# Experts' tables on chip, the first weights loaded under the scatter, two scatters in flight, and the projections' weights and transposes rearranged

## The chip, the core and the metric

The kernel runs on one core of a Trainium2 chip. TensorE (PE) multiplies matrices and transposes, VectorE (DVE) and ScalarE (ACT) work element by element, GpSimd (POOL) runs the scatters, and SyncE (SP) issues most DMAs. The metric is the device time of one execution in microseconds (us); the time before is 4079.79 us, the median of 3 runs (4078.11 to 4089.42).

## The reference

Two layers over 4096 tokens of width 256, everything in float32:

```
xn = layernorm(x)
s  = L0_attn(xn)                      # agent attention: one vector agv, a softmax per token
e  = argmax(xn @ centroids.T)         # 8 experts, one per token
h  = relu((xhat * ln_g[e] + ln_b[e]) @ w1[e].T + b1[e])       # 256 -> 1024
y  = xn + h @ w2[e].T + b2[e]                                  # 1024 -> 256
x  = x + s * silu(a * y + (1 - a) * xn),  a = sigmoid(xn @ centroids.T)[e]
xn = layernorm(x)
s  = L1_attn(xn)                      # 16 heads of 16, causal, alibi
g  = silu(L1_ffn(xn))                 # product keys: top 16 of 16384 rows, 8 heads
x  = x + s * g
```

## The kernel before

The program is a row of blocks; every engine has finished its part of a block before the next one starts. The change touches three of them.

`l0_route` finds each token's expert, counts tokens per expert, and gives each token a place in `sorted_x`, where the tokens of one expert stand together, padded to tiles of 128. With 8 experts that is ET = 39 tiles. SP first writes blank rows over all of `sorted_x` (in DMAs of BLANK tiles each); POOL then scatters the 32 tiles of rows with indirect DMAs. Beside it PE, DVE and ACT compute the layer-0 attention, a long chain of small products, to the block's end. The expert of each tile stands in `tile_expert`.

`l0_experts` goes through the 39 tiles. For tile j, SP issues on its one DMA queue: the 128 sorted rows `xs`; then it reads the tile's expert number into a register (`value_load`) and issues the expert's table of scales and biases `tab` (6 KB), the output bias `b2` (128 KB, one row sent to 128 partitions), `w1` and `w2` (1 MB each). All four are counted on one semaphore `w_in`, one for each of 4 buffers. A buffer is free when the second product of the tile four before is summed (`down`) and its bias added (`copied`). PE's order is: first product of j+1, transposes of j+2 (`turn`), second product of j. DVE's order in step j is: relu(j+1), shift(j+2), residual(j-1), normalise(j-2), unit(j-3), gate_input(j). `shift` turns the transposed tile into `xe`, the first product's operand, with the scales of `tab`; it waits for the whole of `w_in`, the weights too. `gate_input` adds `b2` and gives `copied`. POOL scatters each finished tile into `rows1`, one at a time: each waits until the one before has landed (`stored`).

`l1_project` loads the 4096 normalised rows back (8 DMAs of 512 KB), and behind them on the same SP queue the weights `wv`, `wkq`, their biases and the attention's constants, all on one semaphore `w_in`. PE transposes the first two groups of rows and waits for all of `w_in`; then it computes values for 8 groups with the remaining transposes in between, and then 32 steps of key and query projection (`steps`, two products with 512 columns each). ACT adds the bias, DVE splits each into two halves in float16, SP stores them to `kq16` in 8 batches of 4 steps. After batch 4, SP issues the 16 loads of the first pair of heads (`load_pair`), then batches 5 to 7. The first step of batch 7 reuses a buffer that batch 5's store must have left. Last come the lookup's transposes: 8 groups of scaled rows (`unite` on ACT between the steps, `turn_unit` on PE, `take_unit` on DVE and ACT, stores to `xgT` by SP).

Then follow the attention over 8 pairs of heads, and the product-key lookup, which the change does not touch.

Of the kernel before, what the change touches and what calls it, by code (L numbers as in the profile page):

```python
# [25 lines left out]
BLANK, L0_GROUPS = 8, 4  # L26
# [214 lines left out]
def l0_route(nc, mem, d, m):  # L241
# [29 lines left out]
    sig_in, sig_out = mem.sem("sigmoid_in"), mem.sem("sigmoid_out")  # L271
    chain = mem.sem("route_chain")
    with nc.Block() as block:
        @block.vector
        def _(vec):
# [40 lines left out]
            ch.link(nc.vector.tensor_copy(m.tile_expert[0:1, :], tile_e[0:1, :]))  # L316
            ch.link(nc.vector.tensor_tensor(scan[:, :, :], scan[:, :, :], tot[:, :, :], ALU.subtract))
# [103 lines left out]
        @block.sync  # L421
        def _(sp):
            for k in range(0, ET, BLANK):
                n = min(BLANK, ET - k)
                sp.dma_start(d["sorted_x"][k * P:(k + n) * P, :].rearrange("(p r) c -> p r c", p=P),
                             m.blank[:, 0:n, :]).then_inc(blanked, 16)
            sp.wait_ge(blanked, 16 * BLANKS)

# [12 lines left out]
def l0_experts(nc, mem, d, m):  # L441
# [6 lines left out]
    w1 = [t.sb(f"w1{b}", [P, CC, F]) for b in range(B)]  # L448
    w2 = [t.sb(f"w2{b}", [P, FC, C]) for b in range(B)]
    tab = [t.sb(f"tab{b}", [P, TABLE]) for b in range(B)]  # L450
    b2 = [t.sb(f"b2{b}", [P, C]) for b in range(B)]
# [11 lines left out]
    w_in = [mem.sem(f"expert_in{b}") for b in range(B)]  # L463
    stored = mem.sem("x1_rows_stored")
# [10 lines left out]
    LOADS = 4  # L475
# [3 lines left out]
    with nc.Block() as block:  # L479
        @block.sync  # L480
        def _(sp):
            for j in range(ET):
# [62 lines left out]
        def _(vec):  # L545
            ch = Chain(vec, chain)

            def shift(j):
                vec.wait_ge(turned, j + 1)
                vec.wait_ge(w_in[j % B], 16 * LOADS * (j // B + 1))  # L550
# [13 lines left out]
            def gate_input(j):  # L564
                vec.wait_ge(down, j + 1)
                nc.vector.tensor_tensor(y[j % 3][:, :], ps_y[j % 2][:, 0:C], b2[j % B][:, :], ALU.add).then_inc(copied, 1)
# [4 lines left out]
            def residual(j):  # L571
                out = rows[j % S]
                vec.wait_ge(gated, j + 1)
                if j >= S:
                    vec.wait_ge(stored, 16 * (j - S + 1))
# [25 lines left out]
            ch.wait()  # L601
            shift(0)
# [17 lines left out]
        def _(act):  # L620
            def relu(j):
                act.wait_ge(up_a, j + 1)
# [29 lines left out]
        def _(pool):  # L652
            for j in range(ET):
# [4 lines left out]
                if j:  # L658
                    pool.wait_ge(stored, 16 * j)
# [4 lines left out]
                ).then_inc(stored, 16)  # L664
            pool.wait_ge(stored, 16 * ET)
# [35 lines left out]
def load_pair(sp, d, m, p, u):  # L701

    heads = d["kq16"].rearrange("w s (h e) n -> w s h e n", e=HD)
    ka, qa = m.ka[u], m.qa[u]
    for hd in range(2):
        r0 = hd * ROWS
        h = bass.ds(2 * p + hd, 1)
        for which, dst, order in ((0, ka, (0, 1, 0)), (1, qa, (0, 0, 1))):
            for half, r in zip(order, (0, HD, LO)):
                sp.dma_start(dst[r0 + r:r0 + r + HD, :], heads[which, half, h, :, :]  # L710
                             ).then_inc(m.pair_loaded[u].sem, 16)
        sp.dma_start(ka[r0 + SPEC:r0 + LO, :], d["kspec"][h, :, :]).then_inc(m.pair_loaded[u].sem, 16)
        sp.dma_start(qa[r0 + SPEC:r0 + LO, :], d["qspec"]).then_inc(m.pair_loaded[u].sem, 16)


def l1_project(nc, mem, d, m):
# [17 lines left out]
    w_in, summed, added = mem.sem("wv_in"), mem.sem("v_summed"), mem.sem("v_added")  # L734
# [5 lines left out]
    W_LOADS = 6 + len(m.attn_loads)  # L740
    with nc.Block() as block:
        @block.sync
        def _(sp):
            for g in range(TG):
                sp.dma_start(m.held[:, 4 * g:4 * g + 4, :], kept_rows[:, 4 * g:4 * g + 4, C:2 * C]).then_inc(m.rows_in[g], 16)
            sp.dma_start(wv[:, :, :], d["wv"].rearrange("(k p) c -> p k c", p=P)).then_inc(w_in, 16)
            sp.dma_start(bv[:, :], d["bv"].broadcast_to([P, C])).then_inc(w_in, 16)
            for w in range(2):
                sp.dma_start(wkq[:, w, :, :], d["wkq"][w].rearrange("(k p) c -> p k c", p=P)).then_inc(w_in, 16)
            sp.dma_start(bkq[:, :, :], d["bkq"]).then_inc(w_in, 16)  # L750
            sp.dma_start(m.gamma[:, :], d["gamma"]).then_inc(w_in, 16)
            for dst, src in m.attn_loads:
                sp.dma_start(dst, src).then_inc(w_in, 16)
            sp.dma_start(m.factor[:, :, :], kept_rows[:, :, FACTOR:KEPT]).then_inc(factors_in, 16)
            for n in range(0, len(steps), BATCH):
# [5 lines left out]
                if n == len(steps) // 2:  # L761
                    sp.wait_ge(kept[0], 16 * len(steps) // BATCH // 4)
                    sp.wait_ge(kept[1], 16 * len(steps) // BATCH // 4)
                    load_pair(sp, d, m, 0, 0)
            for g in range(TG):
                for c in range(CC):
                    sp.wait_ge(*copied(g, c, 1))
                    sp.dma_start(d["xgT"][:, c, g * QB:(g + 1) * QB], m.xgT[g % 2][:, c, :]).then_inc(m.xg_kept[g % 2], 16)
            sp.wait_ge(w_in, 16 * W_LOADS)
# [4 lines left out]
        def _(pool):  # L774
# [9 lines left out]
            for hd in range(2):  # L784
# [4 lines left out]
                for mask, w in ((m.below_one, P), (m.below_masked, QB)):  # L789
                    nc.gpsimd.affine_select(out=mask[r, :, :], in_=mask[r, :, :], compare_op=ALU.is_ge, fill=0.0,  # L790
                                            base=w - P - 1, pattern=[[ROWS, 2], [-1, w]],
                                            channel_multiplier=1).then_inc(added, 1)

        @block.tensor
        def _(pe):
# [37 lines left out]
            pe.wait_ge(w_in, 16 * W_LOADS)  # L833
# [5 lines left out]
            for n, (w, c, q) in enumerate(steps):  # L839
                if n < 4:  # L840
# [7 lines left out]
            for g in range(TG):  # L848
                turn_unit(g)
# [13 lines left out]
        def _(act):  # L863
# [5 lines left out]

            for g in range(TG):  # L870
# [1190 lines left out]
```

## Time and profile before

| | |
|---|---|
| median of 3 runs | 4079.79 us |
| the profiled execution, its span | 4083.82 us, 4082.0 us |
| mean granted TensorE clock | 0.951 |
| PE, DVE, ACT busy | 3677.6, 3276.3, 2205.8 us |
| layer 0 up to the experts | 0 to 161.5 us |
| experts | 161.5 to 514.9 us |
| projections | 514.9 to 649.4 us |
| attention, lookup | 649.4 to 4082.0 us |

Times of rows are us from the span's start. PE is busy for nine tenths of the span, but the share means little: each stage has its own limit. In the timeline a row is start, duration, engine, line, operation, output and inputs, count, and in brackets how long the engine had been idle and what ended the idle time.

### The profile page before, as it was taken

The numbers are of one execution on the slowest core, as the hardware profiler recorded it, in microseconds if no ns is written. First come the engines' busy times: TensorE is split into PE (matmuls) and PEld (weight loads), VectorE is DVE, ScalarE is ACT, GpSimd is POOL, SyncE is SP. The second block draws the span as 40 slices with busy tenths as digits, with TensorE's granted clock in tenths as the row PEclk, the third lists the DMA queues.
The fourth block names the chain that finished last, engine by engine and source line by source line (L and its number), as shares of the span: only waits on it lengthen the run. The fifth ranks groups of instructions, "written<-read, shape, count | busy, mean of one in ns | idle before, by whom it ended". The sixth has DMA issues, their size and how long they took to land. (4 is left out here: it accounts for less than half of the span.)

```text
span 4082.0 us, 91813 instructions
## 1 busy us (share of the span) xinstructions
PE 3677.6 (90%) x36043; PEld 2375.4 (58%) x36043; DVE 3276.3 (80%) x11000; ACT 2205.8 (54%) x2509; POOL 190.6 (5%) x278
## 2 busy tenths in 40 slices
PE   5899787999999999999999974999999999999989
PEld 4688653333333334333333354877787887777778
DVE  4165546888888888888888629999999999999994
ACT  2055522787878787878787823333443443443442
POOL 0311100000000000000000000000000000000000
PEclk8699986999999999999999987999999999999999
DMA  4599634101010101010100030000000000000000
GB/s 158 218 337 335 253 111 102 43 1 19 2 19 2 19 1 19 1 19 1 19 1 1 1 131 10 14 13 13 13 13 13 13 13 13 14 17 13 13 12 12
DMA packets 94471, 206.18 MB, mean 51 GB/s; under 512 B 19984, under 2 KB 66192, under 8 KB 81616
## 3 DMA queue, kind: packets, MB, share of 16 engines
q1 hardware_dynamic: 86720, 171.40, 13.6%
q0 software_dynamic: 7216, 22.96, 1.5%
q10 hardware_dynamic: 288, 8.39, 0.5%
q8 instruction: 172, 2.82, 0.3%
q14 instruction: 75, 0.61, 0.1%
HBM read 152.67 MB, written 50.03 MB: 50 GB/s over the span
## 5 line engine op out<-in xcount | busy, mean ns | idle before, releaser
L1111 DVE TENSOR_REDUCE mxc<-sq 128x1 f32<-128x512 f32 (+3 forms) x2304 | 1397.8, 642 | 239.0 <-PE sq L1166 141.5
L1033 ACT ACTIVATE pT<-st,abias_pair 128x1024 f32<-128x1024 f32 (+1 forms) x1152 | 1222.9, 1067 | 342.3 <-PE st L1184 199.7
L1166 PE MATMUL sq<-ka,qa 54*128 54x512 f16 (+3 forms) x2304 | 826.7, 377 | 26.2 <-DVE mxc L1111 19.1
L1184 PE MATMUL st<-qa,ka 54*128 54x512 f16 (+1 forms) x2304 | 784.3, 373 | 21.4 <-ACT pT L1033 20.5
L1211 PE MATMUL o<-pT,vpair 128*32 128x256 f32 x8704 | 697.4, 392 | 3.3 <-ACT o_sb L1049 2.8
L1184 PEld LDWEIGHTS st<-qa,ka 54*128 54x128 f16 x2304 | 202.7, 93 | 581.5 <-issue 449.5
L1656 PE MATMUL ps_up<-arena,G 128*128 128x256 f32 x2048 | 482.7, 399 | 25.1 <-DVE G L1847 25.1
L1605 PE MATMUL ps_down<-xh_t,arena 128*128 128x128 f32 x4096 | 471.9, 276 | 5.6 <-ACT G L1683 5.6
L1605 PEld LDWEIGHTS ps_down<-xh_t,arena 128*128 128x128 f32 x4096 | 466.0, 192 | 14.0 <-ACT G L1683 11.5
L1656 PEld LDWEIGHTS ps_up<-arena,G 128*128 128x128 f32 x2048 | 409.2, 201 | 89.0 <-DVE G L1847 28.4
L1712 ACT ACT_TABLE_LOAD x32 | 41.1, 1283 | 511.6 <-PE ps_up L1656 511.5
L1211 PEld LDWEIGHTS o<-pT,vpair 128*32 128x32 f32 x8704 | 172.5, 108 | 238.9 <-issue 224.0
L1166 PEld LDWEIGHTS sq<-ka,qa 54*128 54x128 f16 x2304 | 208.7, 93 | 167.7 <-DVE mxc L1111 124.4
L1593 PEld LDWEIGHTS ps_pick<-B,A 128*128 128x128 f16 x8192 | 220.1, 96 | 134.4 <-DVE G L1847 129.1
L1861 DVE TENSOR_TENSOR A<-rowX,iota 128x4096 f16<-128x4096 f16 x128 | 284.5, 2284 | 0.0
L1593 PE MATMUL ps_pick<-B,A 128*128 128x32 f16 x8192 | 236.5, 177 | 53.1 <-DVE G L1847 46.2
L1683 ACT ACTIVATE G<-ps_down 128x512 f32<-128x512 f32 x256 | 150.2, 597 | 243.7 <-PE ps_down L1605 243.2
L1847 DVE TENSOR_TENSOR G<-ps_pick,G 128x512 f32<-128x512 f32 x256 | 174.6, 682 | 26.6 <-PE ps_pick L1593 25.8
L517 PE MATMUL ps_h<-xe,w 128*128 128x128 f32 x1248 | 150.9, 280 | 36.6 <-DVE xe L552 36.3
L517 PEld LDWEIGHTS ps_h<-xe,w 128*128 128x128 f32 x1248 | 145.7, 195 | 48.7 <-DMA w<-in_w 43.8
L1189 PE MATMUL st<-below_masked,from_one 64*128 64x128 bf16 (+1 forms) x1024 | 152.0, 244 | 0.0
L1582 PE MATMUL ps_sims<-wk,xs_t 128*128 128x512 f32 x256 | 142.5, 664 | 10.4 <-DMA xs_t<-xgT 10.4
(264 smaller groups left out, 4387.7 us busy)
## 6 DMA issues: line engine op xcount, KB each, us to landing
w<-in_w SPq DMA_DIRECT2D x78, 1024.0 KB, 9.3
xs<-sorted_x SPq DMA_DIRECT2D x39, 258.0 KB, 10.8
sorted_x<-blank SPq DMA_DIRECT2D x4, 2064.0 KB, 15.3
kq<-halves SPq DMA_DIRECT2D x8, 1024.0 KB, 4.1
ka<-kq SPq DMA_DIRECT2D x48, 128.0 KB
qa<-kq SPq DMA_DIRECT2D x48, 128.0 KB
b<-in_b SPq DMA_DIRECT2D x39, 128.0 KB, 6.0
rows<-in_x SPq DMA_DIRECT2D x4, 1024.0 KB, 9.1
```

The lines of the kernel that those rows point to most:

```text
L517: last = mm(ps_h[j % 2][:, f // 4, (f % 4) * P:(f % 4 + 1) * P], w1[j % B][:, c, f * P:(f + 1) * P], xe[j % 2][:, c, :], start=(c == 0), s ...
L1033: nc.scalar.activation(pT[s % 4][:, :, q0:], st[:, s % 2, :, q0:], ACT.Exp, bias=abias[u][:, hd, kt:kt + 1]).then_inc(c_exp.sem, 1)
L1111: nc.vector.tensor_reduce(mxc[b % 2][:, hd, a, k:k + 1], sq[:, n % 2, 0:w], AXX, ALU.max).then_inc(c_max.sem, 1)
L1166: last = mm(sq[:, n % 2, 0:w], m.qa[uu][used, q:q + P], m.ka[uu][used, k * QB:k * QB + w], start=True, stop=(k < b))
L1184: last = mm(st[:, s % 2, j, q0:], m.ka[u][used, kt * P:(kt + 1) * P], m.qa[u][used, b * QB + q0:(b + 1) * QB], start=True, stop=(r < 0))
L1189: last = mm(st[:, s % 2, j, q0:q0 + w], m.from_one[half, y, :], m.below_masked[half, y, QB - w:], start=False, stop=(y == 1))
L1211: last = mm(o4[r:r + 32, lo:hi], m.vpair[u][:, GK * g + j, hd, :], pT[(s + hd) % 4][:, j, lo:hi], start=(g == 0 and part == 0), stop=(g == ...
L1593: last = mm(ps_p[g % 2][:, j, :], A[:, k, :], B[:, half, k, :], start=(half == 0), stop=(half == 1))
L1605: last = mm(ps_h[g % 2][:, j, :], m.down[:, c, g * HB + j, :], xh[:, c, :], start=(c == 0), stop=(c == CC - 1))
L1656: last = mm(ps_o[:, 0:C], G[:, j, :], m.up[:, j, :], start=(j == 0), stop=(j == JJ - 1))
L1847: v.tensor_tensor(part, ps_p[g % 2][:, :, :].rearrange("p t j -> p j t"), part, ALU.mult).then_inc(c_w.sem, 1)
L1861: last = v.tensor_tensor(A[:, k:k + P // 4, :].rearrange("p t (g r) -> p t g r", r=RL), rowX[:, k:k + P // 4, :].unsqueeze(2).broadcast_to ...
```

## The change

- Tables: all 8 experts' `tab` are loaded once in `l0_route` (`m.tables`), all of `b2` once at the start of `l0_experts` (1 MB over 128 partitions). DVE reads the tile's expert number into a register of its own and copies the expert's 12 columns (`choose`), and `gate_input` reads `b2` at that register. `shift` waits for `chosen` and no longer for the weights; SP waits for `down` alone before it reloads a buffer.
- First weights: tile 0's `w1` and `w2` are loaded in `l0_route`, behind the blanks, as soon as the first tile's expert is known. Blanks are written in 10 DMAs in place of 5.
- Scatters of finished tiles: two under way, on two semaphores in turn.
- Projections: the weights go on ACT's DMA queue with semaphores of their own (`wv_in`, `wkq_in`), the constants on `attn_in`; the lookup's transposes stand between the projection steps; their stores are issued by POOL; the first pair's loads are cut in two, the second half behind batch 5.

```diff
+            sp.dma_start(m.tables[:, :, :], d["table"]).then_inc(tables_in, 16)
+            sp.wait_ge(named, 1)
+            e = sp.value_load(m.tile_expert[0:1, 0:1], min_val=0, max_val=E - 1)
+            sp.dma_start(m.w1[:, :, :], d["w1"][bass.ds(e, 1), :, :, :]).then_inc(m.first_weights_in, 16)
+            sp.dma_start(m.w2[:, :, :], d["w2"][bass.ds(e, 1), :, :, :]).then_inc(m.first_weights_in, 16)
             sp.wait_ge(blanked, 16 * BLANKS)
...
+                if j == 0:
+                    sp.dma_start(b2[:, :, :].rearrange("p e c -> p (e c)"),
+                                 d["b2"].rearrange("(o e) c -> o (e c)", o=1).broadcast_to([P, E * C])).then_inc(b2_in, 16)
+                    continue
                 if j >= B:
                     sp.wait_ge(down, j - B + 1)
-                    sp.wait_ge(copied, j - B + 1)
                 e = sp.value_load(m.tile_expert[0:1, j:j + 1], min_val=0, max_val=E - 1)
-                sp.dma_start(tab[b][:, :], d["table"][bass.ds(e, 1), :, :]).then_inc(w_in[b], 16)
-                sp.dma_start(b2[b][:, :], d["b2"][bass.ds(e, 1), :].broadcast_to([P, C])).then_inc(w_in[b], 16)
...
+            def choose(j):
+                if j >= B:
+                    vec.wait_ge(relu_a, j - B + 1)
+                expert[j] = vec.value_load(m.tile_expert[0:1, j:j + 1], min_val=0, max_val=E - 1)
+                nc.vector.tensor_copy(tab[j % B][:, :], m.tables[:, bass.ds(expert[j], 1), :].rearrange("p o k -> p (o k)")
+                                      ).then_inc(chosen, 1)
             def shift(j):
                 vec.wait_ge(turned, j + 1)
-                vec.wait_ge(w_in[j % B], 16 * LOADS * (j // B + 1))
+                vec.wait_ge(chosen, j + 1)
...
                 if j + 2 < ET:
+                    choose(j + 2)
                     shift(j + 2)
...
-                if j:
-                    pool.wait_ge(stored, 16 * j)
+                if j >= 2:
+                    pool.wait_ge(*landed(j - 2))
...
                 if n == len(steps) // 2:
...
-                    load_pair(sp, d, m, 0, 0)
+                    load_head(sp, d, m, 0, 0, 0)
+                elif n == len(steps) // 2 + BATCH:
+                    load_head(sp, d, m, 0, 0, 1)
...
+            for g in range(TG):
+                for c in range(CC):
+                    pool.wait_ge(*copied(g, c, 1))
+                    pool.dma_start(d["xgT"][:, c, g * QB:(g + 1) * QB], m.xgT[g % 2][:, c, :]).then_inc(m.xg_kept[g % 2], 16)
...
-            pe.wait_ge(w_in, 16 * W_LOADS)
+            pe.wait_ge(wv_in, 16 * 2)
...
-            for g in range(TG):
-                turn_unit(g)
+                if n - 3 in unit_at:
+                    turn_unit(unit_at.index(n - 3))
...
+            act.dma_start(wv[:, :, :], d["wv"].rearrange("(k p) c -> p k c", p=P)).then_inc(wv_in, 16)
+            act.dma_start(bv[:, :], d["bv"].broadcast_to([P, C])).then_inc(wv_in, 16)
+            for w in range(2):
+                act.dma_start(wkq[:, w, :, :], d["wkq"][w].rearrange("(k p) c -> p k c", p=P)).then_inc(wkq_in, 16)
```

Here `unit_at` is 2, 5, 8, ... 23: ACT scales group g behind step 3g+2, PE turns it behind step 3g+5, DVE and ACT take it behind step 3g+6.

## Rows read from the trace of the kernel before

**Rows 1.** Windows: us, busy of PE, PEld, DVE, ACT, POOL, clock, DMA share, GB/s

```profile
245.00:485.00 240.00, 217.50 (x1462) 197.24 (x1463) 145.51 (x556) 133.35 (x261) 27.80 (x29) 1.00 0.91 331
...
514.90:534.10 19.20, 3.68 (x16) 3.28 (x16) 1.38 (x2) 1.17 (x2) 9.55 (x16) 0.50 1.01 285
...
569.20:624.10 54.90, 54.90 (x130) 24.46 (x129) 32.03 (x57) 30.94 (x58) 0.00 (x0) 1.00 0.52 139
624.10:649.40 25.30, 10.08 (x65) 8.38 (x63) 10.03 (x16) 8.24 (x14) 0.00 (x0) 0.84 0.68 259
```

**Rows 2.** Waits, 205 to 485 us: total us, times, longest

```profile
DVE xe L552 <- DMA w<-in_w: 103.3, 34, 4.1
PEld ps_h L517 <- DMA w<-in_w: 33.9, 24, 2.1
```

**Rows 3.** Timeline, PE: first products of tiles 1, 2, 3 and of tile 38

```profile
182.25 3.81 PE L517 MATMUL ps_h<-xe,w 128*128 128x128 f32 x32 [0.92 <-DVE xe L552]
...
189.57 3.73 PE L517 MATMUL ps_h<-xe,w 128*128 128x128 f32 x32
...
196.81 3.73 PE L517 MATMUL ps_h<-xe,w 128*128 128x128 f32 x32
...
483.62 3.81 PE L517 MATMUL ps_h<-xe,w 128*128 128x128 f32 x32 [0.64 <-DVE xe L552]
```

**Rows 4.** Timeline, 448 to 467 us: one DVE step, and the loads it releases

```profile
448.90 0.73 DVE L552 TENSOR_SCALAR xe<-ps_t,tab 128x128 f32<-128x128 f32 x2 [3.98 <-DMA w<-in_w]
...
452.16 0.40 DVE L566 TENSOR_TENSOR y<-ps_y,b 128x256 f32<-128x256 f32 x1
453.00 1.12 DVE L560 TENSOR_SCALAR h<-ps_h,tab 128x128 f32<-128x128 f32 x4
...
453.37 0.34 SPq L494 DMA_DIRECT2D tab<-in_table  x1
...
465.99 0.73 DVE L552 TENSOR_SCALAR xe<-ps_t,tab 128x128 f32<-128x128 f32 x2 [3.13 <-DMA w<-in_w]
```

**Rows 5.** Timeline, 161 to 183 us: start of the experts

```profile
161.59 0.32 SPq L489 DMA_DIRECT2D xs<-sorted_x  x1
...
164.32 0.69 PE L508 MATMUL ps_t<-ident,xs 128*128 128x128 f32 x2 [3.69 <-DMA xs<-sorted_x]
...
174.49 6.63 PE L517 MATMUL ps_h<-xe,w 128*128 128x128 f32 x32 [9.47 <-DVE xe L552]
```

**Rows 6.** DMA view, 256 to 266 us

```profile
DMA packets 1074, 4.06 MB, mean 406 GB/s; under 512 B 293, under 2 KB 421, under 8 KB 676
```

**Rows 7.** Line views of L494 (tab) and L495 (b2): from issue to landing

```profile
DMA to landing us min/median/max: 1.8/3.3/13.3
...
DMA to landing us min/median/max: 4.9/6.0/13.6
```

**Rows 8.** Line view of L493, SP's register read: ns min/median/max

```profile
L493 SPq TENSOR_LOAD <-tile_expert x39: 263/268/498, 161.9 to 469.7; - x39
```

**Rows 9.** Timeline, 499 to 520 us: the last three scatters

```profile
500.60 0.96 POOL L660 DMA_INDIRECT rows<-x_rows,token_number  x1 [3.20 <-DVE x_rows L591]
...
504.50 0.96 POOL L660 DMA_INDIRECT rows<-x_rows,token_number  x1 [2.94 <-DMA rows<-x_rows,token_number]
508.20 0.96 POOL L660 DMA_INDIRECT rows<-x_rows,token_number  x1 [2.74 <-DMA rows<-x_rows,token_number]
```

**Rows 10.** Timeline, 515 to 535 us: PE at the start of the projections

```profile
519.99 3.68 PE L802 MATMUL ps_kq<-ident,arena 128*128 128x128 f32 x16 [25.66 <-DMA arena<-rows]
...
534.17 1.22 PE L814 MATMUL ps_v<-wv,arena 128*128 128x256 f32 x2 [10.51 <-DMA pick<-in_pick]
```

**Rows 11.** Timeline: a group's 8 transposes, DVE's stall; line view of L759: store to landing

```profile
540.00 1.04 PE L802 MATMUL ps_kq<-ident,arena 128*128 128x128 f32 x8
...
628.61 0.43 DVE L913 CAST halves<-x 128x512 f16<-128x512 f32 x1 [9.05 <-DMA kq<-halves]
...
DMA to landing us min/median/max: 4.0/4.1/13.9
```

More of the change, by code:

```diff
@@ L25 @@
 FACTOR, KEPT = 2 * C, 2 * C + 4
-BLANK, L0_GROUPS = 8, 4
+BLANK, L0_GROUPS = 4, 4
 BLANKS = -(-ET // BLANK)
@@ L462, in l0_experts @@
     xs_in = [mem.sem(f"sorted_rows_in{b}") for b in range(3)]
-    w_in = [mem.sem(f"expert_in{b}") for b in range(B)]
-    stored = mem.sem("x1_rows_stored")
+    w_in = [m.first_weights_in] + [mem.sem(f"expert_in{b}") for b in range(1, B)]
+    stored = [mem.sem(f"x1_rows_stored{b}") for b in range(2)]
+    b2_in, chosen = mem.sem("output_biases_in"), mem.sem("table_chosen")
+    landed = lambda j: (stored[j % 2], 16 * (j // 2 + 1))
     turned, shifted = mem.sem("tile_transposed"), mem.sem("tile_shifted")
@@ L601, in _ @@
             ch.wait()
+            choose(0)
+            choose(1)
             shift(0)
@@ L698, in at, with load_head, load_pair @@
         return i * self.per + (self.credit + k)
-def load_pair(sp, d, m, p, u):
+def load_head(sp, d, m, p, u, hd):
     heads = d["kq16"].rearrange("w s (h e) n -> w s h e n", e=HD)
     ka, qa = m.ka[u], m.qa[u]
-    for hd in range(2):
[L706 to L713, printed above, removed]
+    r0 = hd * ROWS
+    h = bass.ds(2 * p + hd, 1)
+    for which, dst, order in ((0, ka, (0, 1, 0)), (1, qa, (0, 0, 1))):
+        for half, r in zip(order, (0, HD, LO)):
+            sp.dma_start(dst[r0 + r:r0 + r + HD, :], heads[which, half, h, :, :]
+                         ).then_inc(m.pair_loaded[u].sem, 16)
+    sp.dma_start(ka[r0 + SPEC:r0 + LO, :], d["kspec"][h, :, :]).then_inc(m.pair_loaded[u].sem, 16)
+    sp.dma_start(qa[r0 + SPEC:r0 + LO, :], d["qspec"]).then_inc(m.pair_loaded[u].sem, 16)
+def load_pair(sp, d, m, p, u):
+    for hd in range(2):
+        load_head(sp, d, m, p, u, hd)
 def l1_project(nc, mem, d, m):
@@ L739, in l1_project @@
     steps = [(w, c, q) for c in range(CC) for w in range(2) for q in range(NQ)]
-    W_LOADS = 6 + len(m.attn_loads)
+    unit_at = [3 * g + 2 for g in range(TG)]
     with nc.Block() as block:
@@ L763, in _ @@
                     sp.wait_ge(kept[1], 16 * len(steps) // BATCH // 4)
-                    load_pair(sp, d, m, 0, 0)
-            for g in range(TG):
[L766 to L769, printed above, removed]
+                    load_head(sp, d, m, 0, 0, 0)
+                elif n == len(steps) // 2 + BATCH:
+                    load_head(sp, d, m, 0, 0, 1)
+            sp.wait_ge(attn_in, 16 * len(m.attn_loads))
             for b in range(2):
@@ L879, in _ @@
                                      scale=(float(HD) ** -0.5 if w else 1.0)).then_inc(biased, 1)
-                if n % 4 == 3:
-                    if n == 3:
+                if n in unit_at:
+                    if n == unit_at[0]:
                         act.wait_ge(factors_in, 16)
-                    unite(n // 4)
-            for g in range(TG):
-                take_unit(act, lambda o, i, k: nc.scalar.activation(o, i, ACT.Identity, scale=k), g, 1)
+                    unite(unit_at.index(n))
+                if n - 4 in unit_at:
+                    take_unit(act, lambda o, i, k: nc.scalar.activation(o, i, ACT.Identity, scale=k),
+                              unit_at.index(n - 4), 1)
         @block.vector
@@ L916, in _ @@
                                         ALU.subtract).then_inc(split, 1)
-            for g in range(TG):
-                take_unit(vec, lambda o, i, k: nc.vector.tensor_scalar(o, i, k, None, ALU.mult), g, 0)
+                if n - 4 in unit_at:
+                    take_unit(vec, lambda o, i, k: nc.vector.tensor_scalar(o, i, k, None, ALU.mult),
+                              unit_at.index(n - 4), 0)
     t.ctx.close()
@@ L1937, in build @@
         m.place, m.tile_expert = one.sb("place", [P, NT], U32), one.sb("tile_expert", [1, ET], I32)
+        m.tables = one.sb("tables", [P, E, TABLE])
+        m.w1, m.w2 = one.sb("w10", [P, CC, F]), one.sb("w20", [P, FC, C])
+        m.first_weights_in = mem.sem("expert_in0")
         three = Memory(nc, sems)
@@ L2040 @@
         "centT": w["L0_ffn_centroids"].T,
-        "table": table.transpose(1, 0, 2),
+        "table": table,
         "w1": w["L0_ffn_w1"].reshape(e, f, CC, P).transpose(0, 3, 2, 1),
```

46 lines of the change are left out of this document (27 added, 19 removed).

## The prediction

> **What bounds the kernel now.** I read the windows first, to find the stages that the change touches and who is idle in them; then the waits of the long one; then the timeline of single tiles, for the order in which the waits feed each other; then the DMA view, for what the queue could do.
>
> The experts from 245 to 485 us keep PE 217.5 of 240 us busy at clock 1.00 with DMA busy at 0.91 and 331 GB/s [rows 1]: neither is full. What ends the idle time is the weights: 34 times, 103.3 us, DVE's shift waits for them, and 33.9 us of that comes through to PE's first product [rows 2]. The reader should see that the wait is a loop, not a full queue. Shift stands ahead of the bias addition in DVE's order, so late weights make `copied` late: shift starts at 448.90 when the weights of its tile land, the bias addition of two tiles earlier comes at 452.16, and only then, at 453.37, does SP issue the next tile's loads; that tile's shift starts at 465.99 [rows 4]. Two tiles take 17.1 us by this loop. While PE has its data it needs 196.81 - 189.57 = 7.24 us a tile; from tile 1 to tile 38 it takes 483.62 - 182.25 = 301.4 us, or 8.15 us a tile [rows 3].
>
> In the projections PE does 3.68 us of work in the first 19.2 us [rows 1]: it waits 10.51 us for the last constant on the queue [rows 10]. The 32 projection steps are PE's alone (54.90 of 54.90 us), and after them come 25.3 us with PE 10.08 us busy [rows 1], opened by DVE's wait of 9.05 us for a store [rows 11].
>
> **The change, part by part.** All in the profiled execution's times (4083.82 us, 4.0 above the median of the runs).
>
> *Steady tiles.* Shift no longer waits for weights, and SP reloads a buffer at `down`, so three tiles of weights can be ahead. Then the longest of three cycles sets the pace. PE: 7.24. DMA: two of 1024 KB, 258 KB of rows in, 258 KB of rows out, 2.66 MB; at the 406 GB/s that the queue moves while it is kept fed [rows 6], 6.5 us. DVE: from shift's start to the end of relu 453.00 + 1.12 - 448.90 = 5.22 us [rows 4], plus `choose`. Its copy of 12 columns I estimate at 0.15 us, from 0.40 for the bias addition's 256 [rows 4], its two waits at 0.1; its register read is not in the trace on DVE. SP's takes 0.27 us [rows 8]; with register arithmetic around it I estimate 0.75. From below it costs nothing, when the sequencer does it while the relu runs; from above I double it, 1.5. The cycle is 6.2 us (5.5 to 7.0), under 7.24. Behind `choose` on DVE wait shift, residual and gate input: PE needs shift one product and a half later, so the read has cover of about 2 us; without it every 0.1 us above 1.9 costs 3.7 us over 37 tiles. So PE sets 7.24: 37 x 7.24 = 267.9, against 301.4: 33.5 us.
>
> The Trainium skill (DMA: Bandwidth & Descriptors, Bandwidth) says that for HBM to SBUF the HBM side binds at about 358 GB/s for a core; by it 2.66 MB would take 7.4 us, and the pace would be DMA's. The trace does not agree: it shows 406 GB/s over 10 us [rows 6].
>
> *First tile.* Tile 0's rows land and its transposes run from 164.32 to 165.01 [rows 5]; `choose` is done by then (its cover: the 2.7 us until the rows land). Shift 0.73, so the first product starts at 165.9 and not 174.49; at the same cold rate, 6.63 us [rows 5], it ends at 172.5, the transposes and shift of tile 1 bring tile 1's product to 174.1. Its weights must be there: on the queue stand the rows, all of `b2` (1.05 MB), tile 1's rows and 2.1 MB. The `b2` load is not in the trace. From below it goes at 406 GB/s, 2.6 us; from above, a row of 128 KB to 128 partitions needs 4.9 - 1.8 = 3.1 us more than the table ahead of it on the empty queue [rows 7], eight times that is 25 us. It has rows of 8 KB like the weights, so I take 3 us: weights land at 164.3 + 3.0 + 0.7 + 5.2 = 173.2, just in time. Tile 1 starts at 174.1 in place of 182.25 [rows 3]: 8.1 us. At the upper bound it starts at 195 and loses 13.
>
> In the block before, the tables, the register read and the 2.1 MB stand behind the blanks on SP. Nothing waits there for SP; the scatters share the DMA and may end up to 2.1 MB / 406 GB/s = 5 us later, beside the attention chain that runs to the block's end at 161.5. They cost nothing as long as that chain is last. More and smaller blanks move the same bytes: nothing either way.
>
> *Last scatters.* The last three stand at 500.60, 504.50, 508.20, the latter two held by the landing before [rows 9]. With two under way the second goes right behind the first and the third waits for the first, at 504.5: 3.7 us. Inside the loop POOL waits for DVE, so nothing.
>
> *Start of the projections.* PE's transposes run from 519.99 for 3.68 us [rows 10], to 523.7; values then started at 534.17. Now the weights (0.9 MB) share the DMA with 4.2 MB of rows from the start. Without sharing cost PE would go on at 523.7, 10.5 us earlier; if all 0.9 MB went ahead of the second group of rows, at 331 GB/s [rows 1], it would be 2.7 later. I take 2.1: 8.4 us. ACT issues six DMAs first; its own first copy waits for PE's transposes anyway.
>
> The skill's same page (Issuing engines are not separate DMA queues) speaks against this part: queues of several engines run on the same 16 DMA engines and only the issue time is saved. By it the whole 2.7 is lost, 7.8 in place of 8.4; what remains is won by order, since the wait no longer covers the last constant.
>
> *End of the projections.* PE's steps grow by 8 groups of 1.04 [rows 11], 8.3 us: PE is the limit there, so this is paid in full. DVE's 32.03 and ACT's 30.94 us of 54.90 [rows 1] leave room for the takes. POOL, idle there [rows 1], issues 16 stores; at about 1 us, as its scatters take [rows 9], and 12 us between two uses of a buffer, they are covered. DVE's 9.05 us go: batch 5's store has only half the pair's loads ahead and is wanted 8 steps after its own issue. What is late next is the last store: PE ends at 624.1 + 8.3 = 632.4, then ACT and DVE at about 1 us a step each [rows 1], 2.1, store 4.1 [rows 11], change of block 1.5 (an estimate): attention at 640.1 in place of 649.5: 9.4 us.
>
> Sum: 33.5 + 8.1 + 3.7 + 8.4 + 9.4 = 63.1. 4083.82 - 63.1 = 4020.7; from the median, 4016.7. Attention and lookup are the same instructions and I take them as unchanged.
>
> **Rivals.**
> - *The DMA stays the experts' bound.* Each load starts on a drained queue and pays its slow start. For: dips below 331 GB/s pull the mean down although 406 is possible [rows 1, 6]. Against: with three tiles ahead a late start is not on PE's path. At 331 GB/s 2.66 MB take 8.0 us: 37 x 0.8 = 30 us of the gain lost, 4046; halfway, 4032. Chance 0.13.
> - *The one `b2` load is slow.* For: the small one took 3.1 us alone [rows 7]. Tile 1 at 195 costs 21: 4038; halfway 4028. Chance 0.10.
> - *The projections give little*, because units between steps break PE's row or the pair's loads still delay a store: 9.4 becomes 0, 4026. Chance 0.08.
> - *The change doesn't do what it says in the loop*: `down` itself comes late through relu or ACT and the pace stays near 8.15: 4050. Chance 0.03.
> - *Slower: DVE's register read stalls DVE.* Place: `choose` in each tile, with everything of DVE behind it. The other gains, 29.6 us, are used up when a tile takes 8.15 + 29.6/37 = 8.95 us, that is from a read of 3.5 us on, against 0.27 to 0.75 by SP's. At 4.5 us it is 4116. Chance 0.03.
>
> **How the numbers follow.** My forecast has 0.63: 4017, its own range 4005 to 4027. The rivals that stay faster reach 4050; to 4046 at most 0.1 is left out above. Below, attention may drift and the sharing at the projections cost nothing: 4004. Range 4004 to 4046. A measurement here tells about 0.3%, 12 us, from no change. Faster 0.95, same 0.02, slower 0.03.
>
> **What would show it.** After: first products 7.24 us apart from tile 1 to 38, with no wait of shift or PE for weights; tile 1's at about 174; the last scatter about 3.7 us after the one two before it; values at about 10.9 us after the projections' start; no DVE wait for a store; attention 115 to 118 us after the projections' start, before 134.5. A pace above 7.5, or tile 1 after 180, makes the sum wrong, and the DVE row ahead of shift or the DMA view says which rival it is.

## The result, and the profile after

The changed kernel takes 4018.03 us, the median of 4 runs (4014.42 to 4021.9), against 4084.61 of the kernel before in the same comparison: a ratio of 0.9835, 95% interval 0.9809 to 0.986. The prediction was 4017, faster.

| | before | after |
|---|---|---|
| span of the profiled execution, us | 4082.0 | 4017.3 |
| first products, tile 1 to tile 38, us | 301.4 | 268.1 |
| projections' start (first load) to the attention's first product, us | 134.7 | 116.8 |
| attention and lookup, us | 3432.4 | 3430.1 |

The windows of the stages that were changed, with the same columns as [rows 1]; the first goes from tile 1's first product to tile 38's:

```profile
174.50:442.70 268.20, 268.16 (x1851) 252.91 (x1852) 191.93 (x717) 164.66 (x325) 31.62 (x33) 1.00 0.96 358
470.40:479.90 9.50, 3.75 (x17) 3.35 (x18) 1.32 (x2) 0.59 (x1) 8.95 (x16) 0.50 0.87 261
513.90:577.00 63.10, 62.08 (x193) 30.72 (x191) 39.40 (x71) 39.12 (x72) 8.66 (x16) 1.00 0.61 193
577.00:590.00 13.00, 2.68 (x16) 1.50 (x17) 3.26 (x8) 0.17 (x1) 2.52 (x4) 0.66 0.61 206
```

PE now has no idle time between tile 1 and tile 38: 268.16 of 268.20 us. The DMA is busy at 0.96 beside it; whether it had anything to spare is tested below. From PE's last projection step to the attention's first product it took 25.1 us before and takes 11.2 us now (the last window above also holds 2.8 us of the attention).

The waits of the experts' steady stretch, 175 to 442 us (what waited for what; us in all, times, longest), which answer to [rows 2]:

```profile
DVE xe L572 <- PE ps_t L519: 29.5, 37, 0.8
DVE h L580 <- PE ps_h L528: 23.5, 37, 2.2
```

No wait for weights is left, of DVE or of PE; DVE waits for PE, 0.8 us a tile at shift and 0.6 at the relu. PE's first products of tiles 0, 1, 2 and 38, which answer to [rows 3, 5]:

```profile
167.87 5.54 PE L528 MATMUL ps_h<-xe,w 128*128 128x128 f32 x32 [0.91 <-DVE xe L572]
174.54 3.81 PE L528 MATMUL ps_h<-xe,w 128*128 128x128 f32 x32 [0.91 <-DVE xe L572]
181.86 3.73 PE L528 MATMUL ps_h<-xe,w 128*128 128x128 f32 x32
...
442.68 3.73 PE L528 MATMUL ps_h<-xe,w 128*128 128x128 f32 x32
```

(442.68 - 174.54)/37 = 7.247 us a tile; 7.24 was predicted. The experts' block began at 163.38, its first load, and not at 161.59 [rows 5], 1.8 us later. That lies within the spread of executions: in the runs below whose `l0_route` is the same it began at 161.2 to 166.0.

The end of the scatters, which answers to [rows 9]: the second of these goes right behind the first, and the last waits for a landing.

```profile
459.76 0.96 POOL L688 DMA_INDIRECT rows<-x_rows,token_number  x1 [3.26 <-DVE x_rows L615]
461.03 0.96 POOL L688 DMA_INDIRECT rows<-x_rows,token_number  x1 [0.30 <-issue]
463.61 0.96 POOL L688 DMA_INDIRECT rows<-x_rows,token_number  x1 [1.62 <-DMA rows<-x_rows,token_number]
```

The projections: first load, first product of the values, DVE's stall, the last store, and the attention's first loads and product, which answer to [rows 10, 11]:

```profile
470.39 10.28 SPq L780 DMA_DIRECT2D arena<-rows  x8
...
479.88 1.49 PE L846 MATMUL ps_v<-wv,arena 128*128 128x256 f32 x3
...
574.17 0.43 DVE L954 CAST halves<-x 128x512 f16<-128x512 f32 x1 [2.49 <-DMA kq<-halves]
...
578.54 0.39 SPq L788 DMA_DIRECT2D kq<-halves  x1
586.91 1.25 SPq L738 DMA_DIRECT2D ka<-kq  x3
...
587.16 0.26 PE L1208 MATMUL sq<-ka,qa 54*128 54x128 f16 x1 [11.19 <-SPq L776]
```

Values start 9.5 us after the projections' first load (19.3 before), the projection steps at 43.5 (54.5 before), the attention at 116.8 (134.7 before).

The whole difference of the two profiled spans, 64.7 us, by place: steady tiles 33.2; first tile 9.5 from the block's start (20.66 - 11.16), less the 1.8 by which the block began later; scatters 3.6 (from tile 38's product to the projections 31.3, now 27.7); the projections up to their steps 11.0, from there to the attention 6.9; attention and lookup 2.3.

### The profile page after: what moved, and what is told of

It reads as the page before. It is cut to its first block and busy times, and to the rows that moved or that the text cites. A ratio compares the mean times of both kernels' runs of the same rounds, so it can differ in the third digit from the quotient of the medians.

```text
span 4017.3 us, 91830 instructions
## 1 busy us (share of the span) xinstructions
PE 3661.8 (91%) x36043; PEld 2372.1 (59%) x36043; DVE 3287.4 (82%) x11039; ACT 2207.8 (55%) x2509; POOL 199.3 (5%) x294
## 5 line engine op out<-in xcount | busy, mean ns | idle before, releaser
L1208 PE MATMUL sq<-ka,qa 54*128 54x512 f16 (+3 forms) x2304 | 828.0, 377 | 33.2 <-DVE mxc L1153 19.2
L1698 PE MATMUL ps_up<-arena,G 128*128 128x256 f32 x2048 | 476.1, 396 | 25.1 <-DVE G L1889 25.1
L1889 DVE TENSOR_TENSOR G<-ps_pick,G 128x512 f32<-128x512 f32 x256 | 174.6, 682 | 25.1 <-PE ps_pick L1635 24.4
```

The source lines that it names most:

```text
L1208: last = mm(sq[:, n % 2, 0:w], m.qa[uu][used, q:q + P], m.ka[uu][used, k * QB:k * QB + w], start=True, stop=(k < b))
L1698: last = mm(ps_o[:, 0:C], G[:, j, :], m.up[:, j, :], start=(j == 0), stop=(j == JJ - 1))
L1889: v.tensor_tensor(part, ps_p[g % 2][:, :, :].rearrange("p t j -> p j t"), part, ALU.mult).then_inc(c_w.sem, 1)
```

## The experiments

The attention and the lookup, the same instructions in all these kernels but for a wait of SP's that two of them move, took 3421.6 to 3440.9 us in the profiled executions. So medians a few us apart say little here, and small parts are read from positions in the trace, counted from the start of their own block.

### Which edit made the steady tiles faster

**Waits put back, small loads left out.**

```diff
 def shift(j):
     vec.wait_ge(turned, j + 1)
+    vec.wait_ge(w_in[j % B], 16 * LOADS * (j // B + 1))
 ...
     sp.wait_ge(down, j - B + 1)
+    sp.wait_ge(copied, j - B + 1)
```

> The changed kernel with the two waits of the kernel before put back in the experts (DVE's shift waits for the weights of its tile, SP waits for `copied` before it reloads a buffer); the tables and `b2` stay on chip, so each tile still loads 0.13 MB and 256 small rows less than before. Theory A, the loop of waits set the old pace: first products 7.8 to 8.15 us apart, shift waiting for weights again in most tiles, time 4018 + 37 x (0.55 to 0.9) = 4038 to 4051. Theory B, the small loads of each tile (`tab`, `b2`) set it: 7.25 us apart, 4018.

4024.69 us (4017.65 to 4028.74). First products of tiles 1 and 38, and a row of the waits from 175 to 442 us:

```profile
173.69 3.81 PE L529 MATMUL ps_h<-xe,w 128*128 128x128 f32 x32 [2.03 <-DVE xe L574]
...
441.83 3.73 PE L529 MATMUL ps_h<-xe,w 128*128 128x128 f32 x32
```

```profile
DVE xe L574 <- DMA w<-in_w: 41.5, 26, 3.1
```

Shift waits for weights again, 41.5 us, but the tiles stay 7.247 us apart. Theory A, on which the prediction's largest term rested, is refuted in this form: with the tables on chip the old waits cost PE nothing between tile 1 and tile 38. Tile 1 itself comes 12.3 us after the block's first load, against 11.2 in the changed kernel.

**Small loads put back, waits left out.**

```diff
+sp.dma_start(tab2[b][:, :], ...).then_inc(w_in[b], 16)   # read by nobody
+sp.dma_start(b22[b][:, :], ...).then_inc(w_in[b], 16)
 sp.dma_start(w1[b][:, :, :], ...).then_inc(w_in[b], 16)
```

> The changed kernel with the loads of `tab` and `b2` of each tile put back on SP's queue ahead of the weights, into buffers that nobody reads; PE's first product waits for them with the weights, DVE's shift does not. Theory A (loop of waits): PE still has three tiles of weights ahead, 7.25 us apart, 4018 to 4022. Theory B (the small loads): about 8.15 us apart, 4051. Theory C, the DMA binds at the 358 to 359 GB/s that it moves in the changed kernel (busy 0.96): 0.13 MB more in 2.6 MB is 5%, so 7.6 us apart, 4031.

4021.31 us (4017.69 to 4031.15). First products of tiles 1 and 38, and the DMA from 200 to 440 us:

```profile
175.29 3.84 PE L532 MATMUL ps_h<-xe,w 128*128 128x128 f32 x32 [3.32 <-DMA w<-in_w]
...
443.46 3.73 PE L532 MATMUL ps_h<-xe,w 128*128 128x128 f32 x32
```

```profile
DMA packets 26334, 91.41 MB, mean 381 GB/s; under 512 B 7366, under 2 KB 11588, under 8 KB 17842
```

7.248 us apart: theories B and C fall. The queue simply moved 381 GB/s where it moves 359 in the changed kernel over the same stretch, so 359 was what PE asked for and no limit. Only the start is later: tile 1 comes 13.7 us after the block's first load, against 11.2.

**Both put back.** The two diffs above together.

> Both of the last edits together: shift waits for the weights and SP for `copied`, and the loads of `tab` and `b2` stand ahead of the weights again (two scatters under way, first weights and tables on chip as in the changed kernel). Theory D, the loop has a length: 4.5 us from a shift to the issue that it releases plus the time from that issue to the landing of the last weights, per two tiles. Without the small loads that is 4.5 + 8.5 to 9, 6.6 a tile, under PE's 7.25 (no loss); with them their two issues (1.0 to 1.4) and 1.0 to 2.4 us of later landing come on top, 7.7 to 8.2 a tile, time 4018 + 37 x (0.45 to 0.95) = 4035 to 4053. Theory E, the pace of before came from something else (one scatter at a time in the loop, tables read from the weights' buffers): 7.25 here too, 4018 to 4024.

4053.62 us (4050.83 to 4060.35). First products of tiles 1 and 38, and rows of the waits from 175 to 442 us:

```profile
178.45 5.44 PE L533 MATMUL ps_h<-xe,w 128*128 128x128 f32 x32 [4.46 <-DVE xe L578]
...
485.77 3.81 PE L533 MATMUL ps_h<-xe,w 128*128 128x128 f32 x32 [1.20 <-DVE xe L578]
```

```profile
DVE xe L578 <- DMA w<-in_w: 82.4, 27, 5.9
PEld ps_h L533 <- DMA w<-in_w: 34.5, 18, 4.7
PE ps_h L533 <- DVE xe L578: 28.3, 19, 4.5
```

8.306 us a tile, the pace of before and a little more, and a little above theory D's 8.2. Theory D holds in the main: the loop has a length, and only both edits together make it longer than PE's two tiles, 14.5 us. In the run with the waits alone, a turn near the median is this: issue, and the shift that those weights release.

```profile
385.55 0.33 SPq L508 DMA_DIRECT2D w<-in_w  x1
...
395.44 0.73 DVE L574 TENSOR_SCALAR xe<-ps_t,tab 128x128 f32<-128x128 f32 x2 [0.89 <-DMA w<-in_w]
```

9.9 us, plus 4.6 from a shift to the issue that it releases, is 14.5 for two tiles. From 175 us on, the turns that end with a wait for weights (25 of 35) take 13.0 to 16.1 us, median 14.6, so on the mean the loop is about as long as PE's two tiles. Theory D's 13.0 to 13.5 are the shortest turns and not the mean; the short ones follow long ones and make up for them. With the small loads ahead of the weights a turn near the median is:

```profile
353.72 0.33 SPq L510 DMA_DIRECT2D tab<-in_table  x1
...
365.98 0.73 DVE L578 TENSOR_SCALAR xe<-ps_t,tab 128x128 f32<-128x128 f32 x2 [2.89 <-DMA w<-in_w]
```

12.3 + 4.5 = 16.8 for two tiles, 8.4 a tile. The turns that end so (32 of 34) take 15.4 to 18.3 us, median 16.8; in the kernel before the median is 16.6.

**Both, with buffers reloaded at `down`.** The run above without its wait for `copied`.

> As the run with both edits, but SP reloads a buffer at `down`, not at `copied`. Theory D: the issue no longer stands behind shift on DVE but behind PE's second product, which follows the first product of the next tile, so the loop is closed over three tiles or more; shift still waits for weights at times, first products 7.25 to 7.4 us apart, 4018 to 4024. Rival: the wait of shift for the weights is enough by itself when the landing is late (it holds up relu and residual behind it), 7.7 or more, 4035 or more.

4038.44 us (4030.87 to 4049.89); tile 1 at 175.77, tile 38 at 456.31, 7.582 us a tile; shift waits 72.8 us for weights. Between the two expectations, so both missed: of the 1.06 us a tile that the old loop costs here, `copied` is 0.72 and shift's own wait 0.33.

### The register read on DVE

```diff
+for _ in range(5):
     expert[j] = vec.value_load(m.tile_expert[0:1, j:j + 1], ...)
```

> The changed kernel with DVE's register read done five times in each `choose` (0.30 + 0.19 + 0.02 us each by the sequencer's rows, so 2.6 us in place of 0.5). By the prediction's cover of about 2 us (1.9 less the first read) a tile becomes longer by 2.6 - 1.9 = 0.7 us: pace 7.9, 4018 + 26 = 4044. Rival: the sequencer reads while DVE's relu before it still runs (1.13 us) and DVE idles 1.3 us a tile anyway, so 2.4 us or more are covered: pace 7.25 to 7.4, 4018 to 4023. If a read stopped DVE in the way of the slower rival (nothing covered) the pace would be 5.19 busy + 0.8 + 0.6 + 2.6 = 9.2, 4090.

4031.5 us (4020.75 to 4040.04); tile 1 at 176.14, tile 38 at 449.03, 7.375 us a tile. One `choose` in the changed kernel, and one with five reads:

```profile
249.05 1.13 DVE L580 TENSOR_SCALAR h<-ps_h,tab 128x128 f32<-128x128 f32 x4 [0.57 <-PE ps_h L528]
250.10 0.16 DVE L565 COPY tab<-tables 128x12 f32 x1
251.06 0.73 DVE L572 TENSOR_SCALAR xe<-ps_t,tab 128x128 f32<-128x128 f32 x2 [0.80 <-PE ps_t L519]
```

```profile
303.61 1.12 DVE L581 TENSOR_SCALAR h<-ps_h,tab 128x128 f32<-128x128 f32 x4
306.65 0.17 DVE L566 COPY tab<-tables 128x12 f32 x1 [1.93 <-issue]
```

One read takes 0.30 us and 0.21 more for the register operations behind it, all on DVE's sequencer (DVEq):

```profile
L564 DVEq TENSOR_LOAD <-tile_expert x39: 298/304/558, 163.7 to 437.4; - x39
```

It hides wholly: the copy starts with the end of the relu. Five leave DVE idle for 1.93 us here; most of that takes the place of waits for PE that DVE had anyway (0.8 and 0.6 us a tile), and a tile becomes 0.13 us longer where 0.7 were expected. The cover was larger than the prediction took, and its slower rival would have needed reads of another size.

### The first weights

The two loads of tile 0 moved from `l0_route` to the experts' block, behind the rows and `b2`.

> The changed kernel with tile 0's weights loaded by SP at the start of the experts, behind the rows and all of `b2`, not while the rows are scattered. Theory A: PE waits for them as before; rows 2.0, `b2` 3 and 2.1 MB at about 400 GB/s 5.2 us end at 174 instead of the first product's start at 167.9, tile 1 at about 181 and the time 4018 + 6 to 7 = 4024 to 4025. Rival, the pace makes up for a late start (loads run ahead, 0.96 DMA): 4018 to 4020, since later tiles' weights then are late on the queue anyway and PE catches up; it can't be less than the shift of tile 1, so any gain back would show as a pace under 7.25.

4030.4 us (4023.26 to 4038.95). PE's first products of tiles 0 and 1:

```profile
176.46 6.06 PE L524 MATMUL ps_h<-xe,w 128*128 128x128 f32 x32 [7.48 <-DMA w<-in_w]
183.65 3.81 PE L524 MATMUL ps_h<-xe,w 128*128 128x128 f32 x32 [0.92 <-DVE xe L568]
```

The block's first load is at 165.47 here, so tile 1 comes 18.2 us after it, against 11.2: 7.0 us, as theory A has it, and no later tile makes any of it up (7.247 a tile).

### One scatter at a time

```diff
-if j >= 2: pool.wait_ge(*landed(j - 2))
+if j >= 1: pool.wait_ge(*landed(j - 1))
```

> The changed kernel with one scatter at a time, as before. Theory A: only the last three scatters are held by a landing, so the last products stay where they are and the projections start 3.6 us later (4022). Rival: with the DMA busy at 0.96 a scatter takes 8.9 us to land, more than a tile of 7.25, so one at a time is slower than the tiles: POOL falls behind, the six buffers of rows fill up, and DVE waits for them; at 8.9 + 1.5 us a tile this is up to 37 x 3 = 110 us, less by what the six buffers hold; about 4080 to 4130.

4036.73 us (4035.07 to 4039.59), a time between the two theories'. The trace decides: tiles stay 7.248 us apart, and from tile 38's product to the projections it takes 31.5 us in place of 27.7. That is 3.8 us, theory A; the block began 2.0 us later, and 10.8 of the rest lie in the attention and lookup, which this edit doesn't touch. All four runs had a mean granted clock of 0.946 to 0.948, against 0.954 and 0.955 in the changed kernel's.

```profile
462.38 0.96 POOL L688 DMA_INDIRECT rows<-x_rows,token_number  x1 [3.26 <-DVE x_rows L615]
466.16 0.96 POOL L688 DMA_INDIRECT rows<-x_rows,token_number  x1 [2.82 <-DMA rows<-x_rows,token_number]
470.04 0.96 POOL L688 DMA_INDIRECT rows<-x_rows,token_number  x1 [2.92 <-DMA rows<-x_rows,token_number]
```

### The projections' weights on SP's queue

```diff
-act.dma_start(wv[:, :, :], ...).then_inc(wv_in, 16)    # and the five after it
 ...
     sp.dma_start(m.held[:, 4 * g:4 * g + 4, :], ...)
+sp.dma_start(wv[:, :, :], ...).then_inc(wv_in, 16)     # and the five after it
```

> The changed kernel with the projections' weights, biases and `gamma` issued by SP behind the eight loads of rows, as before, but with their new semaphores of their own (values wait for `wv` and `bv` alone). Theory A, own queue and own semaphore share the 9.8 us gained at the start: here `wv` and `bv` are issued 8 to 10.5 us after the projections' start and land 6 to 7 us later, values start at 15 to 17 us, 5.5 to 7.5 later than the 9.5 of the changed kernel, time about 4024. Rival 1, it was the wait for the last constant alone: values at 9.5 to 11, 4018. Rival 2, it was the queue alone: values at 19, 4027.

4023.73 us (4019.06 to 4025.47); first load, issue of `wv`, first product of the values:

```profile
471.39 6.83 SPq L780 DMA_DIRECT2D arena<-rows  x8
478.26 1.88 SPq L781 DMA_DIRECT2D wv<-in_wv  x1
...
486.88 6.41 PE L852 MATMUL ps_v<-wv,arena 128*128 128x256 f32 x16 [7.90 <-DMA bv<-in_bv]
```

Values at 15.5 us, theory A: of the 9.8 us gained at the start 6.0 are the queue's, and the 3.8 that remain are put down to the semaphores. The attention begins 7.8 us later than in the changed kernel, at 124.6.

### The projections' end

**Units last.** `turn_unit` and `take_unit` after the 32 steps again, ACT's scaling at its old places, the rest as changed (POOL issues the stores).

> The changed kernel with the lookup's transposes (`turn_unit`, `take_unit`) after the 32 projection steps, as before, the rest of the change kept. PE's steps end 8.3 us earlier, 98 us after the projections' start. Theory A, the units in between gain because the tail after the steps was bound by takes and stores: before it took 25.3 us, of which 6.5 of the stall of 9.05 us are gone by the split load of the pair, so 98.3 + 18.7 = 117, against 116.8: the units in between by themselves are worth nothing, the split load made the gain (4018). Rival: the tail stays at 25 us (the two buffers of `xgT` and their stores pace it, not the stall), attention at 123 to 124, 4025: the units in between made the gain.

4021.2 us (4018.84 to 4025.34), attention 125.1 us after the projections' start. Rows of the waits from 545 to 652 us:

```profile
DVE xgT L958 <- DMA xgT<-xgT: 13.8, 6, 6.9
...
PE ps_v L859 <- DVE xgT L958: 8.2, 3, 6.4
```

The rival holds: 8.3 us. What paces the tail in this run is neither PE's transposes nor DVE's stall (1.2 us here) but the two buffers of `xgT`, whose stores the takes wait for. Between the steps, six us apart in the changed kernel, they wait 0.4 us in all. It isn't the tail of before unchanged, though. With the stall gone the first take comes 56.9 us after the first projection step and not 63.4, but from there to the attention it takes 24.6 us in place of 16.7: the stores, now issued by POOL, land up to 7.2 us after their issue (before, by SP, up to 4.3), and the block ends only after POOL's last one has landed (POOL's drain of 3.5 us; see the last wait moved, below). What the split load would be worth with SP's stores was not run.

**The pair's loads at once.** Both heads behind batch 4's store, the units in between.

> The changed kernel with both heads' loads of the first pair issued after batch 4's store, as before, the units still in between. Theory A, the split load made the gain: DVE's wait for the store is about 9 us again in place of 2.5, attention 6.5 us later, 123 after the projections' start, 4024.5. Rival: with the units in between, the stores stand 12 us apart and not 8, so the store of batch 5 is wanted later and the stall stays under 4 us: attention at 117 to 118, 4018 to 4020.

4017.55 us (4013.37 to 4035.69), attention 119.15 us after the projections' start, 2.4 later:

```profile
583.99 0.43 DVE L952 CAST halves<-x 128x512 f16<-128x512 f32 x1 [5.02 <-DMA kq<-halves]
```

The stall is 5.0 us, and the attention's start too lies between the two expectations. So the split of the loads is worth 2.4 us where the units stand between the steps. From the first projection step to the attention it is 80.2 us before, 81.5 with the split alone, 75.7 with the units in between alone, 73.3 with both; POOL issues the stores in the last three.

**The last wait moved.** A version that goes on from the change:

```diff
-for b in range(2):                       # end of l1_project, SP
-    sp.wait_ge(kept[b], 16 * len(steps) // BATCH // 2)
 ...
 for p in range(1, PAIRS):                # l1_attention, SP
     sp.wait_ge(c_pv.sem, c_pv.at(p, -GROUPS))
+    if p == PAIRS // 2:
+        for b in range(2): sp.wait_ge(m.kq_kept[b], 16 * 4)
     load_pair(sp, d, m, p, p % 2)
```

> The changed kernel with the wait for the landing of the last four stores of `kq16` taken out of the end of the projections and put ahead of the load of pair 4 in the attention, the first that reads them (the two `halves` buffers stay allocated until then). Theory A: the 8.4 us from the last store's issue (578.54) to the attention (586.91) are this wait alone; the attention begins about 1 us after the last step, at about 578.5 to 579.5, 8 us earlier: 4010. Rival: the first pair's loads, sharing the DMA with the stores, or the change of block hold the attention as long: 4014 to 4018.

4015.37 us (4008.98 to 4022.14), ratio to the kernel before 0.9841 (0.9811 to 0.9871): not told apart from the changed kernel by its time. In the trace the attention begins 113.5 us after the projections' start, 3.3 earlier and not 8:

```profile
579.24 0.39 SPq L788 DMA_DIRECT2D kq<-halves  x1
583.73 1.25 SPq L738 DMA_DIRECT2D ka<-kq  x3
...
583.91 0.26 PE L1208 MATMUL sq<-ka,qa 54*128 54x128 f16 x1 [7.81 <-DVEq L1182]
```

4.5 us remain between the store's issue and the next block although nothing waits for that store. The trace shows what holds the block: POOL, which issues its last two stores of `xgT` at 572.1 and 572.6. At the end of its part of the block its sequencer (POOLq) shows a row DRAIN of 10.66 us; SP's, of 7 ns, stands at 579.8. From the view of line 776, the block's frame (ns min/median/max, first and last start in us):

```profile
L776 POOLq DRAIN  x1: 10658/10658/10658, 572.5 to 572.5; - x1
...
L776 SPq DRAIN  x1: 7/7/7, 579.8 to 579.8; - x1
```

POOL's drain ends at 583.2, 0.7 us after the later of the two stores has landed (9.9 us after its issue), and the attention's first load follows at 583.73. In the changed kernel the drain ends at 583.2 too, so there the wait for the last store of `kq16` costs only what goes beyond that. The kernel before, whose stores SP issued, had no such end: its last store of `xgT` landed at about 650.5, after the attention's first load at 649.27.

**A third `halves` buffer on top of it.** SP's wait for the first four stores then stands ahead of batch 4's store and not behind it.

> The kernel with the late wait for the stores, with a third `halves` buffer, so that DVE waits for the store of three batches before and not of two. The run with the late wait began the attention at 113.5 us, 3.3 earlier than the changed kernel, because 4.5 us lay between the last store's issue and the attention's first instruction without any wait for a store. Theory A: DVE's stall of 3.06 us goes, the last DVE step ends about 1.5 us after PE's last step in place of 3, attention at 112 us, 4012 to 4014. Rival: PE's last step isn't held by the stall and the change of block waits for another engine, so 113.5 stays: 4014 to 4015.

4023.99 us (4011.1 to 4025.0); in the profiled execution the attention and lookup, which the third buffer doesn't touch, took 3438.9 us against 3426.5 in the run before it. DVE's stall is gone, but the attention stays where it was, 69.9 us after the first projection step in both (114.0 after the projections' start): the rival. The other engine is POOL again, whose drain ends at 583.6, 0.7 us after its last store has landed; the attention's first load follows at 584.05.

```profile
L776 POOLq DRAIN  x1: 10642/10642/10642, 573.0 to 573.0; - x1
```

That the attention would begin earlier if SP issued these stores, or POOL issued them sooner, is read from the two traces; no run tries it.

## Why the prediction was right, and where only its sum was

*Steady tiles: 33.5 predicted, 33.2 measured; the reason was half right.* The loop of waits that the prediction read in [rows 4] exists, and both edits together bring it back. Cutting it, as the prediction has it, is enough: with the small loads back on the queue the tiles stay 7.248 us apart. But the step "Shift no longer waits for weights, and SP reloads a buffer at `down`" gave all the gain to the waits. Taking `tab` and `b2` off the queue shortens a turn of the loop from 16.8 us to about PE's two tiles, and that is enough by itself too. The two are not parts that add: each alone gives the 33 us, and the other then gives nothing. The prediction's rows held half of this: on the mean the loop was 2 x (8.15 - 7.24) = 1.8 us too long for two tiles. That the small loads ahead of the weights make more than that (12.2 against 10.0 us from issue to shift, the medians of the two runs) only the runs show.

*DMA.* The sum took 2.66 MB at 406 GB/s, 6.5 us a tile (two times 1024 KB and two times 258 KB are 2.63 MB; the 6.5 stays); it moved 358 at 0.96 busy, because PE asked for no more. The rival that the DMA stays the bound is refuted by the run with the small loads: 381 GB/s over 240 us. The Trainium skill (DMA: Bandwidth & Descriptors, Bandwidth) has the HBM side bind at about 358 GB/s for transfers between HBM and SBUF; the same section gives about 358 for each core when both cores of an HBM domain stream, and 425 measured for one core with the other idle. The rate in the changed kernel looks like the 358, but the 381 decides against a bound there in this case.

*DVE.* Its cycle was taken as 6.2 us. Busy time is 191.93/37 = 5.2 us a tile, the copy 0.16 (0.15 taken), the register read 0.30 + 0.19 + 0.02 us (0.75 taken) and hidden under the relu. Right, with more room than thought. The slower rival's own sum was a little off: with a cover of 1.9 us, a read of 4.5 us gives 37 x 2.6 = 96 us and 4113, not 4116.

*First tile: 8.1 predicted, 9.5 measured from the block's start*, of which the early weights are 7.0; the block began 1.8 us later in this execution, so 7.7 are left in the spans. The unknown in it, the one load of `b2`, landed 4.9 us after its issue, near the 3 us of transfer that were taken and far from the 25 of its upper bound; that rival is out. The product ran 5.54 us where 6.63 were taken. No run shows a cost of the loads in `l0_route`: with them the experts began between 161.2 and 166.0, without them, in one run, at 165.47. The finer cut of the blanks was not undone by itself.

*Last scatters: 3.7 predicted, 3.6 measured, 3.8 by the run that undoes it.*

*Start of the projections: 8.4 predicted, 9.8 measured* at the values, 11.0 at the first projection step. The mis-sized term is the sharing of the DMA: 2.1 us taken, 10.5 - 9.8 = 0.7 measured. The loss of the whole transfer, 2.7 us, that the prediction worked out beside it did not come. The Trainium skill (the same page, Issuing engines are not separate DMA queues) says that DMAs of several engines interleave on the same 16 DMA engines and that only the time to issue them is saved. That the queue of its own is worth 6.0 us agrees with it: `wv` was issued at 470.41 and not 6.9 us behind the rows.

*End of the projections: 9.4 predicted, 6.9 measured, and the reasons were wrong.* The steps with the units in between take 62.1 us (567.23 + 8.75 - 513.87) against 55.1, 7.0 more where 8.3 were taken. After them come 11.2 us where 7.7 were taken: the last store, issued at 578.54, lands 7.7 us after its issue, not 4.1 (DMA view, 576 to 588 us).

```profile
kq<-halves SPq DMA_DIRECT2D x1, 1024.0 KB, 7.7
```

The store ahead of it on the queue, issued at 571.05, took 12.7 us to land and was still under way for 5.2 us of that; a wait behind it on the DMA fits this, but no run takes it apart. A quicker last store alone would not have won the 3.5 us: the run that takes the wait for it out gained 3.3, because POOL's drain holds the block to 583.2. The prediction put that at nothing: it took the 16 stores on POOL as covered.

The gain was put on "DVE's 9.05 go", with the units as a cost. The runs show the reverse: from the first projection step, the units in between make 4.4 of the 6.9, the split load 2.4 more, and a stall of 2.5 us stays. The prediction did not see what the stores of `xgT` cost before the change: their issue, held up by the landings that the takes wait for, fills 14.9 of the 25.1 us of the tail.

```profile
633.65 14.93 SPq L768 DMA_DIRECT2D xgT<-xgT  x16
```

The sum, 63.1, meets 62.4 at the attention's first product by luck: two of these errors, +2.6 at the start and -2.5 at the end, cancel.

## What to carry to other kernels

A wait that shows in a profile is part of a loop; work out the loop's whole length (issue, queue, landing, the work up to the next issue), over many turns and not one, and set it against the bound engine's time: two cuts in the same loop need not add, and one may be enough, as here. Undo each part of a change by itself and then both together before the gain is given to either. Where a stage ends with a row of small stores through two buffers, look whether their landing paces it; here the work gained 4.4 us by standing between other steps. And when DMAs move to another engine, look at what that engine waits for at the end of the block: here POOL's stores held a block that SP's had not.

## What the runs showed of the hardware that was not expected

- A register read on DVE is done by its sequencer while the instruction ahead still runs: 0.51 us of it cost nothing beside a relu of 1.13 us, and five of them, 2.6 us, idled DVE for 1.93 us in the step shown.
- The eight stores of 1 MB in the projections landed 4.0 to 12.7 us after their issue (median 6.0; before 4.0 to 13.9, median 4.1 [rows 11]).
- POOL's drain at the end of the projections lasted 3.5 to 10.8 us and ended 0.7 us after the last store that POOL had issued was in, in the five profiles looked at (the changed kernel's and those of the four runs on the projections' end); SP's took 7 ns in the kernel before, with its last store still under way.
- The attention and lookup differ by up to 19 us between executions of the same instructions; the mean granted clock from 2300 to 2700 us was 0.90 in the changed kernel's profile and 0.86 in that of the run with the waits put back, whose attention and lookup took 10.8 us longer.
